# Own-quadrant copies as transfers instead of GpSimd copies, and the last row pair transposed over 96 partitions

## The edit

GpSimd's copies are gone: `copy_rows` now also sends the pairs to a home's own quadrant (shift 0), so each queue sends six transfers a group where it sent four or five. Pair 6 is sent in two steps, shifts 0 and 1 first (counted in `y_copied`), then 2 and 3 (`y_copied_far`), for which TensorE waits only ahead of the first call a = 1. The last pair is transposed over all 96 partitions at once into `turned`. From there ScalarE (stream 0, and home 2 of stream 1) and VectorE (homes 0 and 1 of stream 1) copy it to the own quadrants, 32 partitions x 256 elements each, and the nine transfers of `copy_last` read `turned` and are spread otherwise over SyncE and ScalarE.

```diff
--- before.py
+++ after.py
@@ -66,8 +66,8 @@
 RUN = W * WORDS
 ABOVE = W - 1 - K // 2
 BIAS_ROW = 6
-COPIED = ((0, 2), (2, 4), (4, 6), (6, 7))
-SENT = 4, 5
+COPIED = ((0, 2), (2, 4), (4, 6))
+WHOLE, PART = 6, 3
 ORDER = ((0, 0), (0, 1), (1, 0), (0, 2), (1, 1), (1, 2))
 BANK = 4
 EVACUATED = ((0, 4), (4, 8), (8, 12), (12, 16), (16, 20), (20, 22), (22, 24))
@@ -114,7 +114,7 @@
 
         y_rows = [sb(f"y_rows{s}", [C, BS, W, 2]) for s in range(STREAMS)]
 
-        turned = sb("turned", [C, RP - 1, 32, STREAMS, BS])
+        turned = sb("turned", [C, RP, 32, STREAMS, BS])
 
         y = sb("y", [128, SLOTS, C, STREAMS, BS])
         bnv = sb("bnv", [C, 4, NB])
@@ -161,8 +161,8 @@
         skip_ready = sems("skip_ready", STREAMS)
         y_ready = sems("y_ready", STREAMS)
         row_turned = sems("row_turned", STREAMS)
-        last_turned = sems("last_turned", HOMES)
-        y_padded, y_kept, y_copied = sem("y_padded"), sem("y_kept"), sems("y_copied", 2)
+        last_kept = sems("last_kept", HOMES)
+        y_padded, y_copied, y_copied_far = sem("y_padded"), sems("y_copied", 2), sems("y_copied_far", 2)
         last_copied = sems("last_copied", HOMES)
         pool_prep = sem("pool_prep")
         inverse_ready, shift_ready = sem("inverse_ready"), sem("shift_ready")
@@ -184,14 +184,14 @@
                         table.tensor, (QUADS - 1 - quad) * PHASE + rp * SPAN * WORDS,
                         [[WORDS, W], [TABLE, C], [1, RUN]])).then_inc(loaded, 16)
 
-        def copy_rows(eng, lo, hi, quads, copied):
+        def copy_rows(eng, lo, hi, quads, shifts, copied):
 
             for s in range(STREAMS):
                 eng.wait_ge(row_turned[s], hi)
             for home in range(HOMES):
                 for quad in quads:
                     k = (quad - home) % QUADS
-                    if k == 0:
+                    if k not in shifts:
                         continue
                     eng.dma_start(
                         y[32 * quad:32 * (quad + 1), lo + k:hi + k, 32 * home:32 * (home + 1)].rearrange(
@@ -201,14 +201,20 @@
 
         def copy_last(eng, home, shifts):
 
-            eng.wait_ge(last_turned[home], STREAMS)
+            eng.wait_ge(row_turned[1], RP)
+            eng.wait_ge(row_turned[0], RP)
             for k in shifts:
                 quad = (home + k) % QUADS
                 eng.dma_start(
                     y[32 * quad:32 * (quad + 1), RP - 1 + k, 32 * home:32 * (home + 1)].rearrange(
                         "p c s b -> p (c s b)"),
-                    y[32 * home:32 * (home + 1), RP - 1, 32 * home:32 * (home + 1)].rearrange(
-                        "p c s b -> p (c s b)")).then_inc(last_copied[home], 16)
+                    turned[32 * home:32 * (home + 1), RP - 1].rearrange("p c s b -> p (c s b)")).then_inc(
+                    last_copied[home], 16)
+
+        def kept(home, s):
+
+            rows = slice(32 * home, 32 * (home + 1))
+            return y[rows, RP - 1, rows, s], turned[rows, RP - 1, :, s]
 
         @block.sync
         def _(sp):
@@ -238,9 +244,12 @@
             load_toep(sp, (0, 1), toep_loaded[0])
             sp.wait_ge(y_padded, 2)
             for lo, hi in COPIED:
-                copy_rows(sp, lo, hi, (0, 1), y_copied[0])
+                copy_rows(sp, lo, hi, (0, 1), (0, 1, 2, 3), y_copied[0])
+            copy_rows(sp, RP - 2, RP - 1, (0, 1), (0, 1), y_copied[0])
+            copy_rows(sp, RP - 2, RP - 1, (0, 1), (2, 3), y_copied_far[0])
             copy_last(sp, 0, (1, 2))
-            copy_last(sp, 2, (1, 2, 3))
+            copy_last(sp, 1, (3,))
+            copy_last(sp, 2, (2, 3))
 
             for n, (lo, hi) in enumerate(EVACUATED):
                 sp.wait_ge(evacuated, n + 1)
@@ -301,12 +310,9 @@
                     load_toep(pool, (2, 3), toep_loaded[1])
             pool.wait_ge(y_padded, 2)
             for lo, hi in COPIED:
-                copy_rows(pool, lo, hi, (2, 3), y_copied[1])
-                for home in range(HOMES):
-                    rows = slice(32 * home, 32 * (home + 1))
-                    nc.gpsimd.tensor_copy(
-                        y[rows, lo:hi, rows].rearrange("p r c s b -> p r (c s b)"),
-                        turned[rows, lo:hi].rearrange("p r c s b -> p r (c s b)")).then_inc(y_kept, 1)
+                copy_rows(pool, lo, hi, (2, 3), (0, 1, 2, 3), y_copied[1])
+            copy_rows(pool, RP - 2, RP - 1, (2, 3), (0, 1), y_copied[1])
+            copy_rows(pool, RP - 2, RP - 1, (2, 3), (2, 3), y_copied_far[1])
 
         @block.scalar
         def _(act):
@@ -354,8 +360,14 @@
 
             act.wait_ge(bias_spread, 1)
             nc.scalar.copy(bias_g[:, :], p_dw[1][:, 0:NG]).then_inc(bias_ready, 1)
+            act.wait_ge(row_turned[0], RP)
+            act.wait_ge(y_padded, 2)
+            for home in range(HOMES):
+                nc.scalar.copy(*kept(home, 0)).then_inc(last_kept[home], 1)
             copy_last(act, 0, (3,))
-            copy_last(act, 1, (1, 2, 3))
+            nc.scalar.copy(*kept(2, 1)).then_inc(last_kept[2], 1)
+            copy_last(act, 1, (1, 2))
+            copy_last(act, 2, (1,))
 
         @block.vector
         def _(dve):
@@ -407,15 +419,6 @@
                 nc.vector.transpose(turned[:, r, :, s].rearrange("p c b -> p b c"),
                                     y_rows[s][:, :, :, :].rearrange("p b x r -> p b (x r)")).then_inc(
                     row_turned[s], 1)
-
-            def turn_last(s):
-
-                dve.wait_ge(y_ready[s], H)
-                for home in range(HOMES):
-                    rows = slice(32 * home, 32 * (home + 1))
-                    nc.vector.transpose(y[rows, RP - 1, rows, s].rearrange("p c b -> p b c"),
-                                        y_rows[s][rows].rearrange("p b x r -> p b (x r)")).then_inc(
-                        last_turned[home], 1)
 
             for s in range(STREAMS):
                 products(s, 0)
@@ -438,9 +441,11 @@
                         bias_picked, 1)
             for s in range(STREAMS):
                 residual(s, LAST)
-                if s == 0:
-                    dve.wait_ge(y_padded, 2)
-                turn_last(s)
+                turn(s, RP - 1)
+            dve.wait_ge(row_turned[1], RP)
+            dve.wait_ge(y_padded, 2)
+            for home in range(HOMES - 1):
+                nc.vector.tensor_copy(*kept(home, 1)).then_inc(last_kept[home], 1)
 
             dve.wait_ge(bias_ready, 1)
             for lo, hi in EVACUATED:
@@ -525,12 +530,14 @@
             pe.wait_ge(bias_ready, 1)
             for n in range(2):
                 pe.wait_ge(toep_loaded[n], 16 * QUADS)
-                pe.wait_ge(y_copied[n], 16 * SENT[n] * len(COPIED))
-            pe.wait_ge(y_kept, HOMES * len(COPIED))
+                pe.wait_ge(y_copied[n], 16 * (WHOLE * len(COPIED) + PART))
             for a, home in ORDER:
                 if a == 0:
-                    pe.wait_ge(last_turned[home], STREAMS)
+                    pe.wait_ge(last_kept[home], STREAMS)
                 else:
+                    if home == 0:
+                        for n in range(2):
+                            pe.wait_ge(y_copied_far[n], 16 * PART)
                     pe.wait_ge(last_copied[home], 16 * REACH)
                 width = (RP - a) * STREAMS * BS
                 for g in range(PER_HOME * home, PER_HOME * (home + 1)):
```

## What the kernel has to compute

```python
h = conv(x, w_i2s * mask, 1x3); h = shuffle(h)
for each row t of 16:                      # a scan, 16 steps
    s = conv(_h, w_s2s, 3) + h[row t]      # 48 -> 192 channels
    o, f, i, g = split(sigmoid(s), 4)
    c = f * c + i * g
    _h = o * tanh(c)
y = x + conv(all _h, w_skip * mask, 1x1) + b_skip
out = bn(dwconv(y, w_lk, 13x13, dilation 1))
for w, r in ((b0 5x5, 1), (b1 7x7, 1), (b2 7x7, 2), (b3 3x3, 3), (b4 3x3, 4), (b5 3x3, 5)):
    out = out + bn(dwconv(y, w, dilation r))
```

## Baseline

| what | value |
|---|---|
| measured time, both runs | 82.44 us |
| the profiled execution's own time | 83.2 us |
| its span | 81.4 us |
| busy: TensorE / VectorE / ScalarE / GpSimd | 86% / 65% / 46% / 56% |
| GpSimd's three copies (L307), each group | 32.23 to 35.46, 41.41 to 44.75, 55.75 to 59.07, 63.57 to 65.50 us |
| first matmul of the convolution starts / last ends | 66.58 / 78.33 us |
| granted clock 65 to 66.5 us / 67 to 70 us / 71 to 78 us | 1.00 / 0.50 / 1.00 |
| DMA busy share 44 to 52 / 52 to 53.6 / 59 to 61.5 / 61.5 to 64.7 us | 0.92 / 0.06 / 0.00 / 0.66 |
| SyncE's copy transfers (L196) begin | 41.68 us, behind the toep transfers issued from 22.85 us |
| L196 issue on GpSimd, median / from issue to landing | 533 ns / 4.1 us |

### Profiler output for the unedited kernel

How to read it: one execution, slowest core, us unless ns; L and a number is a source line. 1 busy time by engine, 2 the same in 40 slices (tenths; PEclk the granted TensorE clock), 3 DMA queues, 4 the chain that set the end, 5 groups by cost and what they waited for, 6 DMA issues and landing times.

```text
span 81.4 us, 1922 instructions
## 1 busy us (share of the span) xinstructions
PE 69.8 (86%) x718; PEld 58.4 (72%) x718; DVE 52.8 (65%) x170; ACT 37.1 (46%) x131; POOL 45.4 (56%) x77
## 2 busy tenths in 40 slices
PE   4959999999999998859995899999488829999940
PEld 4759778787887887638864678886465639999930
DVE  4032455994896787798669957967995992024570
ACT  0591657766775675537644556774455100000000
POOL 4978878992399989940999000099909910000000
PEclk9999999999999999999999999999999985799997
DMA  0999999981036999999999998349704505424376
GB/s 19 275 265 232 290 213 332 203 211 65 8 40 112 167 193 232 231 219 205 223 211 222 216 215 171 63 118 227 236 0 109 181 0 130 110 66 156 110 296 219
DMA packets 12344, 13.82 MB, mean 170 GB/s; under 512 B 7584, under 2 KB 8784, under 8 KB 12144
## 3 DMA queue, kind: packets, MB, share of 16 engines
q1 hardware_dynamic: 10256, 9.05, 46.7%
q0 software_dynamic: 1488, 4.20, 21.8%
q10 hardware_dynamic: 592, 0.47, 2.1%
HBM read 7.03 MB, written 1.97 MB: 110 GB/s over the span
## 4 chain that ended last, share of the span: by engine, by line
PE 65%; DVE 21%; DMA 4%; ACT 3%; issue 2%; ACTq 0%; DVEq 0%
PE p_gates L461 12%; PE p_gates L457 11%; PE p_gates L464 11%; PE p_hT L470 6%; PE p_dw L540 6%; PE p_skip L476 6%; DVE cell L388 5%; DVE prod L383 4%; PE p_gates L540 4%; PE p_hT L540 4%; DMA mi<-in_mask_in 4%; DVE h L393 3%; PE p_hT L471 3%; DVE y L416 3%; DVE y_rows L399 3%; ACT cell L326 2%
## 5 line engine op out<-in xcount | busy, mean ns | idle before, releaser
L196 POOL DMA_DIRECT2D y<-turned x20 | 10.4, 527 | 13.9 <-DVE turned L407 13.6
L457 PE MATMUL p_gates<-wg,xa 128*128 128x192 f32 x64 | 16.3, 340 | 0.9 <-DVE wg L374 0.9
L461 PE MATMUL p_gates<-wg,hT 112*128 112x192 f32 x60 | 16.9, 364 | 0.0
L383 DVE TENSOR_TENSOR prod<-cell 128x96 f32<-128x96 f32 x32 | 10.0, 312 | 10.7 <-ACT cell L326 10.3
L326 ACT ACTIVATE cell<-p_gates 128x192 f32<-128x192 f32 x32 | 10.5, 330 | 12.4 <-PE p_gates L464 12.2
L464 PE MATMUL p_gates<-wg,xr 112*128 112x192 f32 x64 | 16.2, 339 | 0.0
L470 PE MATMUL p_hT<-ident,h 128*112 128x128 f32 x32 | 10.2, 318 | 4.6 <-DVE h L393 4.6
L476 PE MATMUL p_skip<-hT,wk 112*96 112x128 f32 x64 | 12.4, 274 | 0.4 <-ACT hT L336 0.2
L470 PEld LDWEIGHTS p_hT<-ident,h 128*112 128x112 f32 x32 | 4.2, 131 | 11.3 <-DVE h L393 10.1
L399 DVE TENSOR_TENSOR y_rows<-p_skip,xa 96x128 f32<-96x128 f32 x32 | 11.9, 371 | 0.0
L307 POOL COPY y<-turned 32x1024 f32<-32x1024 f32 (+1 forms) x12 | 11.4, 946 | 0.6
(11 more groups left out here) (56 smaller groups left out, 76.8 us busy)
## 6 DMA issues: line engine op xcount, KB each, us to landing
y<-turned POOLq DMA_DIRECT2D x15, 128.0 KB, 4.5
toep<-table SPq DMA_DIRECT2D x4, 384.0 KB, 15.9
toep<-table POOLq DMA_DIRECT2D x4, 384.0 KB, 11.2
y<-turned SPq DMA_DIRECT2D x12, 128.0 KB, 4.8
out<-o_rows SPq DMA_DIRECT2D x5, 256.0 KB, 2.0
xa<-in_x_a SPq DMA_DIRECT2D x1, 1024.0 KB, 11.1
xa<-in_x_a SPq DMA_DIRECT2D x1, 512.0 KB, 6.4
xr<-in_x_r SPq DMA_DIRECT2D x1, 512.0 KB, 13.4
```

Source lines behind the costliest of these rows:

```text
L383: nc.vector.tensor_tensor(prod[s][:, :], cell[s][:, 2 * FEAT:4 * FEAT], cell[s][:, 0:2 * FEAT], ALU.mult).then_inc(multiplied[s], 1)
L457: nc.tensor.matmul(p_gates[s][:, 0:GATES], xa[:, t, s], wg[:, 0, :], start=True, stop=False)
L461: nc.tensor.matmul(p_gates[s][:, 0:GATES], hT[s][:, :], wg[0:KH, 1, :], start=False, stop=False)
```

## Timing with the edit

New time over old: 0.950, so faster.

The changed kernel is faster: the ratio of its time to that of the kernel before is 0.950, with a 95% interval of 0.940 to 0.961. The ratio compares undisturbed executions, for the changed kernel those of 79.12 and 78.26 us; the median of all its 11 executions is 81.89 us (78.26 to 83.37), beside 83.18 us (82.44 to 85.26) for the kernel before. The profiled execution took 79.83 us, its span is 78.0 us.

What follows compares the result with a forecast made beforehand. Bound by the recurrence through VectorE until 61 us, then the last pair's transposes and TensorE's convolution; DMA sets its start at 62.5 us, plus 11.75 and stores 3.1: span 77.3, measured 78.3; predicted 78.2 us, 76.0 to 80.4.

Steps and rivals of the forecast that it cites:

- GpSimd's three groups of copies: In the recurrence: each group of copies slows VectorE by 1.6 us; three groups removed, so about 4.8 us go.
- The start of the convolution: Ahead of the convolution: 61.2 us without the DMA, but pair 6's near copies delay it to about 62.5, from 66.58.
- The rate behind the sum: DMA transfers: later copies moved 219 GB/s at a busy share of 0.82, about 265 GB/s when full.
- the new handling of the last pair: In the tail: one 96-partition transpose replaces three for stream 0; convolution could start about 0.6 us sooner after the recurrence.
- The forecast of the low clock: In the convolution: TensorE will have been idle, so low clock again, 3.56 us for 64 matmuls; convolution keeps 11.75 us.
- The worth of a high clock: In the convolution: if the DMA is in time the clock may stay high, 2 us less, and 1 us less besides.
- From span to time: Whole kernel: a span of 77.3 us was taken to give 78.3 us measured.
- the forecast's upper end: Whole kernel: top of the predicted range, 76.0 to 80.4 us around 78.2 us.

## Afterwards

### Why the prediction was right, and where it was off

**What made the kernel faster: GpSimd's copies no longer hold up VectorE.** The forecast said that each of GpSimd's three groups of copies inside the recurrence cost 1.6 us, since the h of successive streams stood 2.3 and 2.5 us apart over a group instead of 1.6. That was the main cause. The recurrence ended at 58.84 us instead of 63.17; when GpSimd was made to copy again, into a tile that nobody reads, with everything else left as changed, it ended at 63.06 us and the kernel was as slow as before (ratio 0.996, against 0.950 for the change). The affected operations of VectorE are products, state and h, each with two inputs in SBUF; the residual, with one input in PSUM (0.36 us), and the transposes (0.61 us) kept their times beside the copies. Two forms of traffic on GpSimd did no harm to h: its issue of transfers, and memsets of 5.5 us, beside which h took 0.21 us. The Trainium skill, SBUF — State Buffer, section Who interferes with whom, says that a VectorE instruction with two SBUF inputs contends with a GpSimd instruction that reads SBUF, and not with one that only writes it. The traces agree on both counts, with 0.77 to 1.01 us beside copies for operations that take 0.21 or 0.26 us without, and 0.21 us for h beside memsets.

**The size of that term.** 4.8 us were forecast for three groups and 4.33 came. (The h at 40.58, 42.89 and 45.40 us give 1.66 us a group, which was taken as 1.6.) The part from the first group of copies on gave 4.72 us (4.33 + 0.39); 0.39 us were lost earlier, where transposes of h that began at 12.05 and 29.58 us in the trace before began at 12.31 and 29.97 us in the trace after, ahead of anything that was changed. From the first to the last transpose of h the recurrence took 54.4 us before and 49.6 to 50.0 us in five traces without GpSimd's copies, so the term is 4.4 to 4.7 us whatever the trace.

**The start of the convolution.** The forecast held that VectorE would be ready at 61.2 us but that the DMA engines, with twelve more transfers (1.38 MB) to move, would deliver the near copies of pair 6 only at about 62.5. They released the convolution at 63.20 us in one trace and 62.76 in another, and VectorE had been done at 61.8. With the own-quadrant transfers left out the start fell to 61.29 us and was released by VectorE, and the time to 77.0 us. That run takes away bytes and issue time together, so that it was the bytes is likely, not shown. The rate behind the sum, 265 GB/s with the DMA full, is what the trace shows from 53.6 to 59 us.

**What each part was worth.** The forecast gave the new handling of the last pair 0.6 us, and said nothing of the split of pair 6. With the own-quadrant transfers alone, all twelve transfers of pair 6 awaited, the time gained in the recurrence became a pause of TensorE and the start was still 65.99 us; with near copies first added it was 62.64 us. The split itself is worth about 0.8 us of that: in the two traces read for it the last of all twelve landed 0.82 and 0.86 us behind the last near copy. The rest comes from SyncE's queue, which was 3.1 to 3.7 us later with its last transfer of pair 6 in the trace without the split; its first copy had taken 5.26 us to issue. How often that happens is open. Over ten executions the removal of GpSimd's copies without the split gained half as much (ratio 0.974), and the best of them took 80.25 us, beside 79.08 with the split and 78.26 with the whole change. The last pair's handling brought the start 0.6 us nearer to the end of the recurrence where GpSimd's copies were kept (2.78 instead of 3.41 us), as forecast, and nothing once the transfers set the start.

**The clock.** The forecast of the low clock held in the traced executions: the convolution took 11.74 us from first to last matmul, as before (11.75). The worth of a high clock was mis-sized. Given as 2 us, it came to 0.8: with the own-quadrant copies left out the clock stayed at 2.4 GHz and the convolution still took 10.91 us (61.29 to 72.20). Its first two blocks would have been through by about 64.8 us, an estimate from the 1.75 us that the first took; that is 1.9 us less than the 5.37 us before. But the third, the first call a = 1, waited until 65.33 us for home 0's last copies, which landed at 65.2 us, and from its start to the end it was 6.87 us instead of 6.38, for a reason that was not sought.

**From span to time.** The forecast added 1.0 us to a span of 77.3. The spans were 78.0 and 77.6, but the executions they belong to took 79.83 and 79.37 us, 1.8 us more; before it was 83.2 against 81.4, also 1.8. The step compared a span with the time of other executions. The sum was good to 0.7 us on the span and 1.2 to 1.6 us on the time of those two. That 78.2 us falls on the best execution, 78.26 us, is luck: this one had a clock of 1.00 and a span of 76.4, and the forecast counted on the low clock and too little between span and time.

**What was not foreseen: the spread.** Eight of the 11 executions took 81.7 us or more, and their median of 81.89 us lies above the forecast's upper end of 80.4. The forecast describes the best executions, not the usual one, which gained 1.3 us. A start that hangs on transfers in a full DMA varies with their landing: with 1.4 MB less to move the spread fell from 4.3 to 0.9 us on the same chip. Those eight have mean clocks of 0.952 to 0.958. The kernel with the transfers alone showed the same mean in its trace, with a pause of 6.5 us in which the clock fell before the convolution began. That those eight are of this kind, with copies landing 2 to 3 us later, fits but was not seen, as none of them was traced; why the transfers land later in some of them stays open.

**Also open:** the changes to the tail, with GpSimd's copies kept, gained 1.6 to 2.5%, where their earlier start explains 0.6 us. Their best executions had a clock of 1.00, but so had some of the kernel before with spans of 81.0 to 81.7 us, and the traced executions of the two were each held up at 30 us, where a tensor_scalar of VectorE fell beside GpSimd's copies. With the same changes to the tail, GpSimd's copies and the added transfers all in the kernel, nothing of this gain was left (0.996); so what the parts are worth depends on each other, and they do not add up.

### What to carry to other kernels

On a chain that runs through VectorE, look for operations that take three or four times their usual length and for the GpSimd instruction above them; copies on GpSimd that nobody waits for can cost as much as work on the chain, and the distance between successive links of the chain prices them. Ask at once what the freed time runs into: here transfers in a DMA that was already full became the limit, and of that limit the order, those needed first in front, took off about 0.8 us. Before a difference between two traced starts is put down to an edit, compare when the queues issued in both. Compare a traced span with the time of the same execution.

### What the runs showed of the hardware

- A tensor_scalar of VectorE over 96 x 24 elements, 0.23 us as a rule, took 5.00 us beside a GpSimd memset and ended 0.03 us after it (35.77 and 35.74 us). The h, with two SBUF inputs, was unharmed by other memsets of GpSimd (0.21 us). So whether an operation of VectorE waits for a memset depends on its form: the Trainium skill, SBUF — State Buffer, section Who interferes with whom, names tensor_scalar among those that can take a mode which needs the whole port pair shared with GpSimd, and the trace agrees with its 5.00 us.
- A pause of TensorE of 0.86 to 0.88 us ahead of the convolution left the clock high in three traces (the first 64 matmuls within 1.96 us) and was followed by the low clock in two (about 3.5 us for them), after like work.
- SyncE's issue of a copy of 128 KB took 0.60 us as a rule, but 1.6 to 5.3 us for the first one behind its `toep` transfers, with the DMA busy; what stands behind it in the queue is issued later.
